# A two-layer graph network: the finished block's chain on VectorE starts at pair 3 with two steps a pair, and two loads of GpSimd change places

**Trace summary.** How to read it: one execution, slowest core, us unless ns; L and a number is a source line. 1 busy time by engine, 2 the same in 40 slices (tenths; PEclk the granted TensorE clock), 3 DMA queues, 4 the chain that set the end, 5 groups by cost and what they waited for, 6 DMA issues and landing times.

```text
span 666.2 us, 12626 instructions
## 1 busy us (share of the span) xinstructions
PE 636.4 (96%) x4194; PEld 442.2 (66%) x4194; DVE 527.1 (79%) x960; ACT 519.9 (78%) x754; POOL 132.2 (20%) x168
## 2 busy tenths in 40 slices
PE   6899998999999999998999989999999999999994
PEld 6599998899999999996444434444444444444442
DVE  5875966979797979796978858887887888868885
ACT  3694754778787777775989879988989889898893
POOL 3121212232323222211303111111021210201000
PEclk9999998999999999999999999999999999999998
DMA  6999999997979797978999999899988999852000
GB/s 149 106 85 108 98 96 88 95 97 84 100 81 99 81 100 81 100 87 95 107 132 98 129 106 101 110 114 113 103 98 116 102 112 106 96 85 47 16 0 31
DMA packets 142019, 62.54 MB, mean 94 GB/s; under 512 B 104736, under 2 KB 141984, under 8 KB 141984
## 3 DMA queue, kind: packets, MB, share of 16 engines
q0 software_dynamic: 34816, 33.56, 58.2%
q1 hardware_dynamic: 107168, 28.55, 25.7%
HBM read 136.53 MB, written 2.10 MB: 208 GB/s over the span
## 4 chain that ended last, share of the span: by engine, by line
PE 75%; DVE 9%; issue 7%; ACT 5%; DMA 2%; SPq 1%; DVEq 1%; POOL 0%; ACTq 0%; POOLq 0%
PE x_banks L989 22%; PE t_banks L1530 8%; PE t_banks L1532 7%; PE x_banks L1542 7%; PE x_banks L1541 7%; PE t_banks L1531 7%; PE x_banks L1540 7%; DVE work L859 3%; DMA turned<-stage 2%; PE x_banks L306 2%; PE t_banks L974 2%; PE t_banks L932 1%; ACT work L1282 1%; ACT ratio_more L1282 1%; PE x_banks L315 1%
## 5 line engine op out<-in xcount | busy, mean ns | idle before, releaser
L989 PE MATMUL x_banks<-wh,work 128*128 128x129 f32 x2048 | 247.5, 278 | 5.0 <-DVE work L859 4.5
L989 PEld LDWEIGHTS x_banks<-wh,work 128*128 128x128 f32 x2048 | 237.3, 193 | 8.6 <-DVE work L859 6.3
L506 POOL DMA_DIRECT2D stage<-in_adj_dram x128 | 94.5, 740 | 321.6 <-DMA turned<-stage 267.3
L572 ACT ACTIVATE t_banks<-turned 128x1024 f32<-128x1024 uint8 x128 | 131.5, 1028 | 6.5 <-PE t_banks L565 1.6
L1530 PE MATMUL t_banks<-qk_t 128*128 (+1 forms) x256 | 97.1, 379 | 3.8 <-ACT t_banks L572 2.7
L1531 PE MATMUL t_banks<-qk_t 128*128 (+1 forms) x256 | 97.0, 379 | 0.0
L1532 PE MATMUL t_banks<-qk_t 128*128 (+1 forms) x256 | 97.0, 379 | 0.0
L1540 PE MATMUL x_banks<-work,v_parts 128*128 128x512 f16 x256 | 97.0, 379 | 0.0
L1541 PE MATMUL x_banks<-work,v_parts 128*128 128x512 f16 x256 | 97.0, 379 | 0.0
L1542 PE MATMUL x_banks<-work,v_parts 128*128 128x512 f16 x256 | 97.0, 379 | 0.0
L711 ACT ACTIVATE ratio_more<-r_rows,col_factors 128x512 f32 (+1 forms) x128 | 85.0, 720 | 2.7 <-DVE work L859 2.7
(11 more groups left out here) (156 smaller groups left out, 628.4 us busy)
## 6 DMA issues: line engine op xcount, KB each, us to landing
stage<-in_adj_dram POOLq DMA_DIRECT2D x128, 256.0 KB, 8.2
turned<-stage SPq DMA_TRANSPOSE x184, 4.3
x_rows<-in_x_dram SPq DMA_DIRECT2D x4, 512.0 KB, 5.3
out_dram<-y SPq DMA_DIRECT2D x7, 256.0 KB, 7.3
out_dram<-h_exp SPq DMA_DIRECT2D x2, 128.0 KB, 1.8
w_ext<-in_L_gnn_W_dram SPq DMA_DIRECT2D x1, 64.0 KB, 2.0
w_raw<-in_L_gnn_Wq_dram SPq DMA_DIRECT2D x1, 64.0 KB, 1.9
w_raw<-in_L_gnn_Wk_dram SPq DMA_DIRECT2D x1, 64.0 KB, 1.9
```

Source lines behind the costliest of these rows:

```text
L572: return nc.scalar.activation(T[:, slot, :, :], turned(q, v), ACT.Copy, scale=MASK_DROP, bias=-MASK_DROP)
L989: last = nc.tensor.matmul(ACC[:, c, 0:P + 1], WM[:, u % 4, i:i + P], V0[:, jt, :], start=(jt == 0 and c % 2 == 0), stop=(jt == NT - 1), sk ...
```

**Starting point.**

| | us |
|---|---|
| median of three | 669.95 |
| profiled execution | 667.92 |
| its span | 666.2 |
| TensorE busy in the span | 636.4 (96%) |
| VectorE busy | 527.1 (79%) |
| ScalarE busy | 519.9 (78%) |
| GpSimd busy | 132.2 (20%) |
| L989, TensorE, x2048 | 247.5 busy, 5.0 idle before |
| L859, VectorE, `ratio_more`, PSUM edges, x36 | 43.9 busy, 25.8 idle before |
| L506, GpSimd, `stage` loads, x128 | 94.5 busy, 321.6 idle before |

**Computes.**

```python
# x: (4096, 128) f32, adj: (4096, 4096) int32
Wh = h @ W
f1, f2 = Wh @ a[:128, 0], Wh @ a[128:, 0]
e = leaky_relu(f1[:, None] + f2[None, :], 0.2) + 0.5 * cv_values[:, None]
att = softmax(where(adj > 0, e, -9e15), axis=1)
layer0 = elu(att @ Wh)
x = layernorm(x + layer0)
Qn, Kn = cos_normalize(x @ Wq.T), cos_normalize(x @ Wk.T)
att = softmax(where(adj > 0, Kn @ Qn.T, -9e15), axis=1)
layer1 = 0.5 * (att @ x) + 0.5 * x     # rows without an edge: x
out = layernorm(x + layer1)
```

**Modification.** The chain `rows(b - 1)` begins behind pair 3 and takes two steps a pair, where it began behind pair 5 and took three; its 26 steps then end at pair 15 in place of pair 13. In `edges` and `last_edges`, GpSimd's load of quarter 2 of the next block stands ahead of the load of quarter 1 of the block after it.

```diff
@@ edges(b, behind)
                 fin_pool_rstd(pool, fin, b - 1)
+                load_behind_pe(pool, pe_pairs(b + 1, 0), b + 1, 2, 2)
                 load_next(pool, b + 1, b + 2, 1, 1)
-                load_behind_pe(pool, pe_pairs(b + 1, 0), b + 1, 2, 2)
@@ last_edges()
                 fin_pool_norms(pool, fin, NB - 4)
                 fin_pool_rstd(pool, fin, NB - 3)
+                load_behind_pe(pool, pe_pairs(NB - 1, 0), NB - 1, 2, 2)
                 load_next(pool, NB - 1, *chunk(1))
-                load_behind_pe(pool, pe_pairs(NB - 1, 0), NB - 1, 2, 2)
@@ run_block(b, behind), on VectorE
                 if behind > 0:
-                    parts += [(rows(b - 1), at(5), 3)]
+                    parts += [(rows(b - 1), at(3), 2)]
```

**After the run.** Change in run time: -1.2%.

The changed kernel takes 660.76 us (median of four, 660.07 to 665.36). Its ratio to the kernel before, whose median beside it was 670.5 us, is 0.9875, with a 95% interval of 0.9825 to 0.9924. Timed again later it took 660.76 us (659.21 to 662.16), ratio 0.9858 (0.9835 to 0.9881). By the medians it is 9.7 and 9.6 us faster, by the ratios 1.2% and 1.4%.

The account below looks back on a forecast made before the run. TensorE was taken to set the pace in the first layer. Gains of 3 us (waits for VectorE) and 2.5 us (block 2's late load) sum to 5.5 us, 670.0 to 664.5 us, range 660.5 to 668.5.

Parts of the forecast that it names:

- both terms of the sum: First layer: 3 us from TensorE's waits for VectorE's masked products, 2.5 us from the late load in block 2.
- The waits of the products for VectorE: First layer, L989: 0.6 to 0.8 us off VectorE's backlog removes 3 of 4.5 us of TensorE's waits in 7 places.
- most of the wait: Pair 10 in a settled block: 0.6 to 0.8 us less backlog covers most of TensorE's 0.61 us wait.
- The late load in block 2: TensorE's 2.76 us idle and the slow pair after it cost about 4 us; issuing that load first gains 2.5.
- The first step: Block 2: the load for TensorE's transposes, issued first, starts some 4 to 5 us earlier and lands in time.
- The step that failed: Block 2: VectorE still waits for GpSimd's norms power (5.55 us before), so only 2.5 of 4 us are gained.
- The rival on the slower side: Every block: later rstd power delays norms power, VectorE stalls over a microsecond at pair 6 six times; about 674 us; slower 0.06.

Follow-up runs that it names:

- the swap once: Against the kernel before, chain as before, the two loads change places only at the end of block 1: 666.74 us, ratio 0.9966.

**Why the prediction was right, and which terms were mis-sized.**

**The outcome.** Forecast were 664.5 us (660.5 to 668.5) from 670.0, faster by 5.5; measured were 660.76 us, twice, beside 670.3 to 670.5 for the kernel before, faster by about 9.5. The direction and the two places were right. The time lies at the low edge of the range, because both terms of the sum were too small: one stood at 3 us and measured 5.5, the other at 2.5 and measured 4.3. A loss of 1.2 to 1.4 us in the second layer, which the forecast did not have, took a part of this back.

**The main cause.** TensorE no longer waits in the first layer for a late load of edges (2.76 us in block 2, with a slow pair behind it) nor for VectorE's masked products (4.5 us in seven places). The larger part lies in block 2, the third of the first layer's eight blocks of rows, which shrank from 40.25 to 33.88 us: 6.37 us. Both halves of the change have a part in it. With the loads swapped alone that block took 38.74 us in one trace and 36.35 in that of another kernel which does the same work up to there; with the chain moved alone it took 40.96. The other part lies in the settled blocks, 3 to 7, which all run alike: they shrank from 34.61 to 33.94 us each, 3.35 us together, and this comes from the chain alone: 33.94 us also with the old order of loads, 34.62 with the new order and the old chain.

**The waits of the products for VectorE, forecast 3 of 4.5 us: mechanism right, size too low.** The prediction said that two steps moved into VectorE's idle time before pair 4 and one moved behind pair 9 take 0.6 to 0.8 us off its backlog in a block. Pair 10's product began 27.00 us after the block's start before and 26.27 after, 0.73 us earlier; the 0.61 us that TensorE waited for it are gone. The step that was off is "most of the wait": all seven waits went. The five settled blocks gave 3.35 us. The other two waits, 0.82 and 0.66 us at pairs 9 and 10 of block 2, went too, and that stretch of the block became 2.11 us shorter; together 5.46 us. The run with three steps a pair from pair 3 on shows that the pace is needed: 35.41 us a block, with new waits at pairs 8 and 9. That the early start is needed as well is not shown, as the run that has the pace without it brought a different wait.

**The late load in block 2, forecast 2.5 of about 4 us: mis-sized.** The first step held: the load that TensorE's transposes need went out at 83.78 us in place of the second half of a group that began at 89.02, and the wait of 2.76 us and the slow pair behind it (3.17 us against 2.05) vanished. Against the block's start the load went out about 7 us earlier, more than the 4 to 5 that were forecast. The transposes began 13.88 us after the block's start in place of 16.80, and the pair behind them was 1.34 us shorter: 4.26 us. The step that failed was that part of this would come back as VectorE's wait for the norms power, the norms to the power -0.5 that GpSimd makes in one queue with its loads. That wait was 5.55 us before and nothing after. Two things were missed:

- The swap also holds the other load back. Before, both loads started together at 89.02, just ahead of the turning (the DMA transposes) of quarter 3 of the edges; now the second goes out at 100.01. Quarter 3 is turned by 102.28 in place of 107.0, and the norms power runs at 105.15 in place of 109.88. The Trainium skill, "DMA: Bandwidth & Descriptors", section "Queues, rings and completion order", says that each DMA engine takes turns between the queues that have work for it, a packet at a time. By that, a load in flight slows a turning from another queue; the traces agree: quarter 1 of block 2 was turned by 89.02 with no load started behind the group of 72.68, and by 100.01 with one more started at 83.78.
- With the chain begun at pair 3, its two long steps (0.88 and 1.14 us) stand ahead of the wait for the norms power, and no longer behind it. With the loads swapped alone they stood behind it, and TensorE waited for pair 7: 2.71 us in the trace in which quarter 1 was late too (VectorE waited 3.32 us for it), 0.33 us in the trace in which it was in time. With the chain moved alone VectorE waited 4.97 us for the norms power, and TensorE waited for VectorE nowhere in the first layer. So the chain's move pays in block 2 as well, once the data is there: 36.35 us with the swap and the quarter in time, 33.88 with both.

**The two halves by their times.** With the loads swapped alone the kernel took 667.71 us (ratio 0.9958), with the chain moved alone 666.86 (0.994); the product of these is 0.990, where both together measured 0.986 and 0.9875. The intervals are too wide to prove by times alone that the halves help each other; the lengths of block 2 point to it, with one or two traces for each kernel.

**What the prediction did not have: a loss behind the first layer.** From its first score product on, the second layer took 1.2 to 1.4 us longer: 356.2 to 356.3 us in the three traces with the chain begun at pair 3 and two steps a pair, 354.9 to 355.0 in the traces with three steps a pair, the kernel before among them. VectorE begins the last block's chain at 302.01, though ScalarE's copy for it ended at 300.17; before, it began at 309.35, right behind the copy (309.32). The norms follow that much later, and TensorE waits 1.18 us (0.20 and 0.98) around the query and key transposes of block 6.

```profile
309.35 0.17 DVE L460 TENSOR_SCALAR small<-out_rows 128x4 f32<-128x4 f32 x1 [4.14 <-ACT out_rows L720]
```

```profile
302.01 0.17 DVE L460 TENSOR_SCALAR small<-out_rows 128x4 f32<-128x4 f32 x1 [6.23 <-issue]
```

The same late start of VectorE shows in every trace in which the chain runs with two steps a pair, and in none with three. The profile names nothing that VectorE waited for, so its cause stays open. With two steps a pair begun at pair 5 the late start was there (1.69 us) and the second layer took 355.1 us, so a late start does not cost as much in every case.

**The rival on the slower side: real, but out of reach here.** The prediction's strongest way to a slower kernel was a later rstd power (GpSimd's power -0.5 of the variances, ahead of two loads in its queue) that delays loads, turnings and the norms power in every block, at 674 us. In the changed kernel the rstd power comes only 0.8 us later in a settled block, where the prediction had about 2. In block 4 it runs at 186.54, 4.35 us ahead of the next block, and nothing waits for what stands behind it. With the same pace begun at pair 5 it came with the next block's start, VectorE waited 15.1 us in four blocks for the norms power, blocks took 38.67 us, and the kernel 688.66 us. So a start two pairs later is beyond the slack. That case was dearer than the rival's price, but a part of it, not measured apart, comes from the last four steps of the chain, which run in one go at the block's end.

**What to carry to other kernels.**

Two gains that are read from one trace need not add. Ask of each wait that a change removes which wait stands behind it, and whether the other half of the change removes that one. When work is spread thinner between deadlines, look for two bounds: long steps belong ahead of a wait that can be late, and the last result must still come before the in-order queue behind it (here GpSimd's loads) is needed. A load moved forward in a queue takes another one back, and the one held back may be worth as much as the one that came early.

**What the runs showed of the hardware.**

- **The clock after a short idle.** In the run with the chain moved alone TensorE sat idle 4.27 us; in the 3.9 us behind it the granted clock was 0.50 (1.2 GHz), the pair took 3.75 us in place of 2.00 and the next one 2.69. With 2.76 us of idling in the kernel before, the mean granted clock was 0.61 from 105.4 to 109.0 us, and one pair took 3.17 us. The Trainium skill, "TensorE: Matmul & The Clock Gate", section "Part 1: The HAM clock gate", gives 1.2 GHz for the idle state of the engine's clock and 2.4 GHz for the busy one; the 0.50 agrees with the first. A wait for data therefore costs more than its length: 1.75 us more here for the first pair alone.
- **A turning of one quarter is far from constant.** Quarter 1 of block 2 was ready 10.9 us after the block's start in the changed kernel (11.1 in its second trace). Two kernels with the loads swapped and the old chain do the same work up to there, and it was ready after 13.6 us in one's trace and 10.3 in the other's. With the old order of loads it was ready within 0.8 us (0.45 and 0.76). The times of the swap in every block spread over 5.5 us in ten executions, the swap once over 6.1, the kernel with three steps a pair over 1.7; that the landing of this quarter makes that spread fits, but was not shown.
